# Zeros for the two buffers of sorted rows written at other slots, the second buffer's from a tile in DRAM

## The diff under test

The 20 fills of the first buffer go to slots 44 to 91, one each 2.5 slots, and the 20 of the second to slots 96 to 162, one each 3.5 slots. Before, each fourth slot from 0 to 76 had two. The zeros of the first buffer come, as before, from the third buffer of `xin` in SBUF; since the load of a sorted tile writes that one from slot 134 on, the zeros of the second buffer are read from a tile of 256 rows in DRAM, which is written in slot 44. There is one semaphore for each buffer's fills in place of one for both, and only the first group of each buffer waits for it.

```diff
@@ -46,6 +46,8 @@
 SCATTERS = (24, 24, 24, 24, 24, 24, 24, 28, 20)
 SCATTER_STEPS = (2, 2, 2, 2, 2, 2, 1, 0.5, 0.5)
 SORT_IN = (0, 1, 0, 1, 0, 1, 0, 1, 0)
+
+FILL_FROM, FILL_STEPS = (44, 96), (2.5, 3.5)
 ROWS, TILE = P, 2 * P
 UR, KEPT = 12, 16
 NXIN, NACC, NYG, NW = 3, 4, 3, 2
@@ -180,7 +182,8 @@
     plans = nc.dram_tensor("plans", [SUPERS, P, 2 * PLAN], fp32, kind="Internal").ap()
     sort_tiles = [max(tiles(g) for g in range(len(GROUPS)) if SORT_IN[g] == n) for n in range(2)]
     usort = [nc.dram_tensor(f"usort{n}", [sort_tiles[n] * TILE, C], fp32, kind="Internal").ap() for n in range(2)]
-    fills = [usort[n][j * TILE:(j + 1) * TILE, :] for n in range(2) for j in range(sort_tiles[n])]
+    zeros = nc.dram_tensor("zeros", [TILE, C], fp32, kind="Internal").ap()
+    fill_at = {FILL_FROM[n] + int(j * FILL_STEPS[n]): (n, j) for n in range(2) for j in range(sort_tiles[n])}
     ysort = [nc.dram_tensor(f"ysort{n}", [tiles(n) * TILE, C], fp32, kind="Internal").ap() for n in range(NG)]
     tables_v = [table.rearrange("(y x) (a c) -> y x a c", x=WIDE, a=2) for table in tables]
     x_blocks = x.rearrange("b (n r) w c -> (b n) (r w) c", r=2 * BT).rearrange("n (t p) c -> n p t c", p=P)
@@ -263,8 +266,9 @@
 
         s_ident, s_first, s_const, s_wc, s_blocks = (sem(n) for n in ("s_ident", "s_first", "s_const", "s_wc", "s_blocks"))
         plan_out, plan_in = sem("plan_out"), [sem(f"plan_in{h}") for h in range(2)]
-        s_zero, s_border, s_row, s_edge, s_half, s_fill = (
-            sem(n) for n in ("s_zero", "s_border", "s_row", "s_edge", "s_half", "s_fill"))
+        s_zero, s_border, s_row, s_edge, s_half, s_zeros = (
+            sem(n) for n in ("s_zero", "s_border", "s_row", "s_edge", "s_half", "s_zeros"))
+        s_fill = [sem(f"s_fill{n}") for n in range(2)]
 
         a_x = [sem(f"a_x{r}") for r in range(XR)]
         a_tab = [sem(f"a_tab{r}") for r in range(XR)]
@@ -348,12 +352,11 @@
                 if i == 4:
                     sp.dma_start(wc_sb[:], wc).then_inc(s_wc, 16)
 
-            def fill(j):
-
-                if j < len(fills):
-                    if j == 0:
-                        sp.wait_ge(s_row, 3)
-                    sp.dma_start(fills[j].rearrange("(p a) c -> p (a c)", a=2), xin[:, NXIN - 1, :]).then_inc(s_fill, 16)
+            def fill(n, j):
+
+
+                src = xin[:, NXIN - 1, :] if n == 0 else zeros.rearrange("(p a) c -> p (a c)", a=2)
+                sp.dma_start(usort[n][j * TILE:(j + 1) * TILE, :].rearrange("(p a) c -> p (a c)", a=2), src).then_inc(s_fill[n], 16)
 
             def load_plan(s, h):
                 sp.dma_start(plan_st[:, h, :, :].rearrange("p q u -> p (q u)"), plans[s][:, h * PLAN:(h + 1) * PLAN]).then_inc(plan_in[h], 16)
@@ -379,10 +382,15 @@
                 if i is not None:
                     if part == 0:
                         stage_one(i)
-                        for j in (2 * (i - A_FIRST), 2 * (i - A_FIRST) + 1):
-                            fill(j)
                     if part == 2 and (hb := half_image(i - A_LAST)):
                         put_plan(hb)
+                if slot in fill_at:
+                    if slot == FILL_FROM[0]:
+                        sp.wait_ge(s_row, 3)
+                        sp.dma_start(zeros.rearrange("(p a) c -> p (a c)", a=2), xin[:, NXIN - 1, :]).then_inc(s_zeros, 16)
+                    if slot == FILL_FROM[1]:
+                        sp.wait_ge(s_zeros, 16)
+                    fill(*fill_at[slot])
                 if slot == BLOCKS_AT:
                     sp.wait_ge(a_vert, BATCH * A_STEPS)
                     sp.dma_start(blocks, wblk).then_inc(s_blocks, 16)
@@ -409,8 +417,8 @@
                 if (i := TILE_AT.get(slot - LOAD)) is not None:
                     gi = GROUP_OF_TILE[i]
                     j = i - FIRST_TILE[gi]
-                    if i == 0:
-                        sp.wait_ge(s_fill, 16 * len(fills))
+                    if j == 0 and gi < 2:
+                        sp.wait_ge(s_fill[gi], 16 * sort_tiles[gi])
                     if j == 0:
                         for s in range(*GROUPS[gi]):
                             sp.wait_ge(scattered[s % UR], 128 * (s // UR + 1))
@@ -462,7 +470,8 @@
                     col = 2 * (n - BT * GROUPS[gi][0])
                     if col == 0:
                         pool.wait_ge(pos_done, gi + 1)
-                        pool.wait_ge(s_fill, 16 * len(fills))
+                        if gi < 2:
+                            pool.wait_ge(s_fill[gi], 16 * sort_tiles[gi])
                         before = [h for h in range(gi) if SORT_IN[h] == SORT_IN[gi]]
                         if before:
                             pool.wait_ge(x_tr, FIRST_TILE[before[-1] + 1])
```

## The program it belongs to

```python
x = x + dcnv2(_ln_c(x))           # layer norm over channels, then the convolution below
# off = conv3x3(x, offset_kernel) + offset_bias      27 values a pixel: 9 y, 9 x, 9 masks
# samples = xp[b, ys, xs]                            4 corners for each of 9 taps, 256 channels each
# bil = einsum(w, samples) * sigmoid(mask)
# out = einsum(map_all, kernel) + bias
t = _to_tokens(x)
u = _ln_t(t)
# logits = u @ router_w.T; top 2 of 8, weights normalised
# out = u + sum over the chosen e of  weight * (gelu(u @ w1[e] + b1[e]) @ w2[e] + b2[e])
t = t + moe(u)
```

## The kernel as it stood

| | before |
|---|---|
| median of 3 runs | 2550.43 us (2546.56 to 2552.7) |
| profiled execution, its own time | 2552.25 us |
| its span in the profile | 2550.4 us |
| PE (TensorE matmul) busy | 2316.8 us (91%) |
| DVE (VectorE) busy | 1885.0 us (74%) |
| POOL (GpSimd) busy | 1711.1 us (67%) |
| ACT (ScalarE) busy | 1576.1 us (62%) |
| granted TensorE clock, mean | 0.977 |
| DMA, mean over the span | 341 GB/s, 869.58 MB |

### One profiled run, no edit

The page is one execution under the profiler, slowest core; times in us unless marked ns, Lnnn a source line. Parts: engine busy times, 40 slices in busy tenths (PEclk is TensorE's granted clock), DMA queues, the critical chain, the costliest instruction groups (busy, mean ns, idle before and its releaser), DMA issues.

```text
span 2550.4 us, 48440 instructions
## 1 busy us (share of the span) xinstructions
PE 2316.8 (91%) x14358; PEld 2067.1 (81%) x14358; DVE 1885.0 (74%) x5488; ACT 1576.1 (62%) x3808; POOL 1711.1 (67%) x1735
## 2 busy tenths in 40 slices
PE   7798998968999999999999998999999997898895
PEld 6788987857898888888888987888888886787784
DVE  4788898867787789778877888778967896675012
ACT  4554654535666666667666776666666765576675
POOL 1665655777557777777777777777777777655345
PEclk9899999989999999999999999999999999999998
DMA  9999999989999999999999999999999998996465
GB/s 316 369 396 393 389 405 351 324 321 360 335 328 349 376 383 358 349 360 398 363 349 347 392 371 351 352 380 367 341 359 365 383 364 297 357 338 188 144 196 170
DMA packets 369422, 869.58 MB, mean 341 GB/s; under 512 B 49160, under 2 KB 178440, under 8 KB 368912
## 3 DMA queue, kind: packets, MB, share of 16 engines
q0 software_dynamic: 190464, 671.20, 70.8%
q1 hardware_dynamic: 177440, 193.70, 22.2%
q10 hardware_dynamic: 1264, 1.59, 0.2%
HBM read 724.43 MB, written 141.90 MB: 340 GB/s over the span
## 4 chain that ended last, share of the span: by engine, by line
PE 28%; DMA 23%; DVE 17%; POOL 14%; issue 9%; ACT 7%; ACTq 2%; SPq 1%; POOLq 0%; DVEq 0%
DMA arena<-corner_table,plan_st 14%; PE psum L929 11%; POOL arena L453 10%; DVE arena L848 5%; DMA xin<-usort 5%; PE psum L1014 5%; PE psum L973 5%; DVE psum L848 4%; PE psum L1001 3%; POOL usort L470 3%; ACT tile_buf L568 2%; DMA yg<-ysort,pos 2%; ACTq L584 1%; POOL yg L484 1%; PE psum L991 1%
## 5 line engine op out<-in xcount | busy, mean ns | idle before, releaser
L453 POOL DMA_INDIRECT arena<-corner_table,plan_st x1152 | 1134.2, 985 | 503.9 <-issue 244.8
L929 PE MATMUL psum<-wc_sb,bt 128*128 128x256 f32 x4608 | 1109.0, 384 | 28.4 <-ACT bt L557 28.3
L848 DVE SCALAR_TENSOR_TENSOR psum<-arena,plan_st,psum 128x256 f32<-128x256 f32 x1788 | 742.3, 483 | 305.0 <-ACT psum L552 302.9
L929 PEld LDWEIGHTS psum<-wc_sb,bt 128*128 128x128 f32 x4608 | 848.9, 192 | 128.9 <-ACT bt L557 30.5
L552 ACT ACTIVATE psum<-arena,plan_st 128x256 f32<-128x256 f32 x894 | 401.4, 475 | 244.5 <-DMA arena<-corner_table,plan_st 207.3
L557 ACT ACTIVATE bt<-psum 128x512 f32<-128x512 f32 x576 | 338.6, 588 | 185.2 <-PE psum L1001 183.3
L1001 PE MATMUL psum<-ident,arena 128*128 128x128 f32 x2304 | 354.4, 277 | 86.1 <-DVE arena L848 42.1
L1001 PEld LDWEIGHTS psum<-ident,arena 128*128 128x128 f32 x2304 | 284.0, 143 | 170.3 <-DVE arena L848 65.2
L848 DVE SCALAR_TENSOR_TENSOR arena<-arena,plan_st,psum 128x256 f32<-128x256 f32 x894 | 386.7, 473 | 0.0
L848 DVE SCALAR_TENSOR_TENSOR arena<-arena,plan_st 128x256 f32<-128x256 f32 x774 | 316.8, 477 | 88.3 <-ACT arena L552 87.8
L484 POOL DMA_INDIRECT yg<-ysort,pos x256 | 248.9, 972 | 148.8 <-issue 79.3
(11 more groups left out here) (107 smaller groups left out, 1877.2 us busy)
## 6 DMA issues: line engine op xcount, KB each, us to landing
xin<-usort SPq DMA_DIRECT2D x164, 256.0 KB, 6.7
ysort<-tile_buf SPq DMA_DIRECT2D x164, 256.0 KB
arena<-in_x SPq DMA_DIRECT2D x64, 512.0 KB, 12.4
corner_table<-arena SPq DMA_DIRECT2D x128, 256.0 KB, 7.8
arena<-corner_table,plan_st POOLq DMA_INDIRECT x1152, 7.1
out<-acc SPq DMA_DIRECT2D x128, 128.0 KB
usort<-xin SPq DMA_DIRECT2D x40, 256.0 KB
experts<-in_wblk SPq DMA_DIRECT2D x1, 4108.0 KB, 16.4
```

The costliest lines, as they stand in the source:

```text
L453: pool.indirect_dma_start(ring[r], None, tables[s // BLOCKS], bass.IndirectOffsetOnAxis(ap=plan_st[:, v // HU, CORNERS, v % HU:v % HU + 1] ...
L848: dve.scalar_tensor_tensor(out=dst, in0=ring[(2 * slot + t) % RING][:, q * C:(q + 1) * C], scalar=plan_st[:, v // HU, q, v % HU:v % HU + 1 ...
L929: ins = pe.matmul(psum[:, h, t * C:(t + 1) * C], bt[:, q % 2, n:n + P], wc_sb[:, w:w + C], start=False, stop=k9 == TAPS - 1 and k == KC - ...
```

## Expected

It took DMA bandwidth and TensorE together as the bound where the change acts. From 2550.4 us it took 8 us off for the early fills and added 4 for the late ones: 2546 us, range 2534 to 2557.

## Measured

Run time stayed within half a per cent, down by 0.43%.

| | before | after |
|---|---|---|
| median | 2549.36 us (20 runs, 2542.49 to 2556.38) | 2539.27 us (20 runs, 2533.1 to 2545.73) |
| ratio | | 0.9957, 95% interval 0.9949 to 0.9965 |
| profiled execution, its own time | 2552.25 us | 2539.72 us |
| its span | 2550.4 us | 2537.9 us |

The change makes the kernel 10.1 us faster by the medians, and 0.43% (11 us) by the ratio. The profiled executions lie 12.5 us apart, as that of before is some 3 us above its median.

A forecast was written before the change was run, and what follows sets the result against it.

The forecast's parts named there:

- the mechanism of the early stretch: Up to slot 36, 20 fills go away; ScalarE's 66.7 us waits for gathers and GpSimd's 23.1 us for plans hold the gain.
- DMA and TensorE together: In 190 to 320 us both hold the kernel: DMA share 1.03 at 391 GB/s, PE busy 121.76 of 130 us.
- The early gain: Up to slot 36, 20 fills go: 13 us were DMA the only limit, taken as 8 us, all reaching the end.
- from slot 40 to 91 about as many are left as before, only other ones: Slots 40 to 91 keep about as many fills as before; the sum holds no gain or cost for them.
- a third of the later transfers, 4 us, is paid: Slots 96 to 162: 13.4 us of transfers added where DMA share is 0.90 to 0.94; about a third, 4 us, is paid.
- That SyncE loads plans late behind the fills: In the first stretch GpSimd waits 23.1 us for plans that SyncE loads late behind its other transfers.
- The rival, scatters that wait for the last fills,: Slots 91 and 162: GpSimd stops 10 us each for last fills, giving 2560 us; slower by over 0.2% had chance 0.17.
- The tile of zeros in DRAM: Writing 256 KB of zeros once to DRAM was put at 0.7 us.

## Afterwards

### Why the prediction was right, but for two terms of its sum

The forecast was 2546 us, faster, within 2534 to 2557; measured were 2539.3 us. The direction held, and so did the mechanism of the early stretch; the gain was 10.1 us and not 4. Both terms that failed erred the same way, a gain left out and a cost put in, so the sum came out 7 us too high; that 2539.3 still lies inside owes to a range 23 us wide.

**The main cause.** Of the 40 writes of zeros, 256 KB each, which nothing needs until slot 96 or later, 23 were taken out of slots 0 to 84, where the DMA engines have no room, and put where they have some. From slot 12 to 84 the DMA share was 1.04 (400 GB/s from slot 12 to 42), and 20 of the writes, 5.2 MB, stood in slots 0 to 36. Without them slots 12 to 42 took 112.1 us and not 119.0. With these 20 moved to slots 96 to 162 and the other 20 left two in each fourth slot from 40 to 76, the kernel took 2542.6 us, ratio 0.9976, which is 6.1 us by the ratio and 7.9 by the medians. Putting the 20 of the second buffer back into slots 0 to 38 cost 5.4 us of the gain (2544.6 us), and moving the first buffer's 20 from slots 44 to 91 into slots 0 to 38 cost 7 us (2546.3 us). The three agree within their noise. This is somewhat over half of the gain; the rest comes from slots 42 to 84, below.

**What bounds the kernel there: DMA and TensorE together.** This held. With the fills gone the DMA share stays at 1.04 and PE is busy for 109.46 of 112.1 us. The early gain was put at 8 us of the 13.4 us that the transfers take; the runs say 5.4 to 7.9 us. The single traces show more, 6.7 us in slots 42 to 48 on top, after the last early fill: one gather 9.4 us late, PE still for 5.4 us, and then a granted clock of 0.63 over 8 us. All three kernels with early fills issued by SyncE lose time there (27.2 to 29.3 us for slots 42 to 48; PE stood still for 5.4, 3.3 and 2.7 us in one piece, and the granted clock of these slots was 0.88, 0.88 and 0.94), and all without early fills take 22.4 to 22.6 us at a granted clock of 1.00; with the early fills on ScalarE's queue these slots took 22.5 us, but slots 12 to 42 took 121.3 us. So part of the price of the early fills is paid after the last of them, and part of it by the clock.

**The first step that failed: "from slot 40 to 91 about as many are left as before, only other ones".** It gave this stretch no term in the sum. It was worth a third to a half of the gain. With 20 fills in slots 0 to 38, where 20 stood before (in pairs, up to 36), and the first buffer's other 20 singly in slots 44 to 91, the kernel took 2544.6 us, ratio 0.9979, which is 5.4 us under the kernel before by the ratio and 4.6 by the medians. Its trace puts the gain where the spacing changed: slots 12 to 42 took 119.2 us against 119.0 before, slots 42 to 84 took 167.1 against 174.9. From the other side, with the early slots empty, the same 20 in pairs by slot 76 took 2542.6 us, and one each 2.5 slots up to 91 took 2539.3 us: ratio 0.9976 against 0.9957, which is 4.8 us by the ratios and 3.3 by the medians. Counting fills "to slot 91" hid that the room begins at about slot 84: slots 84 to 96 took 50.5 or 50.6 us in all eight kernels, with none to six such transfers issued in them, so there the transfers set no time at all. VectorE does: it was busy for 49.3 or 49.4 us of that stretch in each kernel. Three of the 20 fall there now, worth 2.0 us by an estimate from 0.67 us each (13.4 us for 20). What brings the rest of the step, 1 to 3 us, stays open; the traces cannot settle it, as two executions of the same program differ by 2.8 us in slots 42 to 84. That it is the pairs is not shown, since single fills in slots 40 to 78 took 2542.0 us, ratio 0.9969, with an interval (0.9957 to 0.9981) that meets both.

**The second: a third of the later transfers, 4 us, is paid.** It was nothing that the timed runs can tell from zero. With the 20 late writes doubled, 5.2 MB more in slots 96 to 162, the kernel took 2539.2 us, ratio 0.9957 (0.9941 to 0.9974); four runs, whose interval still allows some 4 us. The traces, good to some 3 us each, show little for the first 20 either: slots 96 to 162 took 267.2 to 269.4 us in three kernels without them and 267.8 to 270.5 us in four with them, 0.8 us more on the mean. The DMA share there goes from 0.92 to 0.96. So the sum should have been about 2550.4 - 6 - 5 + 1, or 2540 us.

**That SyncE loads plans late behind the fills** was read as part of the cause. It is a symptom. With the second buffer's 20 early fills on ScalarE's queue GpSimd waited 13.3 us for plans in slots 12 to 42 and not 23.2, ScalarE waited 39.3 us for gathers and not 33.3, and the time was the same, 2544.55 against 2544.63 us. The Trainium skill, DMA: Bandwidth & Descriptors, section "Rules for kernel authors", says that spreading transfers over the issuing engines brings no bandwidth, as all use the same 16 DMA engines, and saves issue time alone. The two times here, 0.1 us apart, agree with that rule.

**The rival, scatters that wait for the last fills,** did not occur: GpSimd shows no wait for a fill, neither before nor after the change, so splitting the one wait for all fills into two had nothing to save. Its one long wait ahead of a scatter is 21.5 us for PE's reading of the sorted tiles, and was 22.3 us before (the rows of the kernel after, then those of before):

```profile
L479 POOL DMA_INDIRECT usort<-arena,pos x256: 965/993/1486, 440.4 to 2393.0; - x128
...
  issue: 77.6, 255
  PE psum L1000: 21.5, 1
```
```profile
L470 POOL DMA_INDIRECT usort<-arena,pos x256: 965/993/2582, 455.1 to 2408.1; - x128
its engine sat idle before it (us, times) until:
  issue: 77.6, 255
  PE psum L991: 22.3, 1
```

The tile of zeros in DRAM was put at 0.7 us; its issue held SyncE for 8.6 us at 241 us, in a stretch with a DMA share of 1.04, with nothing lost that a trace shows: slots 42 to 48, which begin at 234.4 us, took 22.6 us, and 22.5 us in the kernel with the early fills on ScalarE's queue, which has no such tile.

### What to carry to other kernels

A background transfer that is needed only by some late point has a price that depends on where it stands: here 0.3 to 0.4 us by the timed runs for each 256 KB in slots 0 to 42, at a DMA share of 1.04, and too little to measure in the stretches at 0.89 to 0.96 (at most some 4 us for 20 of them). Cut the trace at the kernel's own steps and not at times, look for the stretches that last equally long whatever the DMA engines carry, as where VectorE is busy for 49.3 of 50.5 us, and put it there, as late as its user allows. Before reading a small difference between two traces, see how far two traces of the same program lie apart: here 2.8 us in 165. Another issuing queue did not help in this kernel, where the DMA engines themselves were full.

### What was not expected of the hardware

- The price of a stall is larger than the stall: 5.4 us of PE standing still were followed by 8 us at a granted clock of 0.63, with 33 matmuls started where the next 8 us had 61. PE's idle time is also no bound on the gain: in slots 12 to 42 it was idle for 5.9 of 119.0 us, and the stretch became 6.9 us shorter, as PE was busy for 113.11 us before and 109.46 us after, for 736 and 735 matmuls. The granted clock was 0.99 and 1.00 there, so it explains only about 1 us of these 3.65; the rest is not explained.
- A DMA share of 0.92 looks nearly full, and 5.2 MB more, and again 5.2 MB more, went in without a change in the time that could be measured (the share was 0.96 and then 0.97); at 1.04 the same 5.2 MB cost 5 to 8 us.
- The same 256 KB fill holds its issuer for a median of 0.33 us on ScalarE's own queue in the full stretch, and for 1.1 to 1.4 us on SyncE's, which also issues the kernel's other plain transfers there. The faster issue brought no shorter time.
